# Gate weights of a mixture-of-experts layer on ScalarE and GpSimd instead of VectorE, with all engines' calls reordered

### What is the reference?

```python
def _L0_ffn_ref(x, w_gate, w_in, w_out):
    logits = (xt @ w_gate.T).astype(jnp.float32)
    top_logits, top_idx = jax.lax.top_k(logits, TOP_K)        # TOP_K = 2 of 8
    top_gates = jax.nn.softmax(top_logits, axis=-1)
    gates = (one_hot(top_idx, E) * top_gates[..., None]).sum(axis=1)
    y = jnp.zeros_like(xt)
    for e in range(E):
        h = xt @ w_in[e].T
        y = y + gates[:, e:e + 1] * (h @ w_out[e].T)
```

### What was edited?

VectorE no longer makes the gates: `moe_gate_sum`, `moe_both`, `moe_gate_inv` and `moe_gates` go from its list. ScalarE makes both softmax weights, as exp(-ln(1 + e)) and e times that, and GpSimd multiplies them onto the two one-hot vectors and adds the two. The semaphore `gates_set` counts one-hot, weighted, ready. Beside this the order of calls changes on PE, DVE, ACT and POOL, and the number of `fill` calls goes from 26 to 27. The diff is cut to its core; of the lists of calls it shows the parts around the experts, before the trees and at the end.

```diff
             def moe_one_hot(h):
                 own(h)
-                step(h, V.tensor_tensor(oh[h][:, :, 0:2, :], iota..., topf..., ALU.is_equal))
-            def moe_gate_sum(h):
-                dve.wait_ge(gate_exp[h], 1)
-                step(h, V.tensor_scalar(gate_sum[h][:], gate_e[h][:], 1.0, None, ALU.add))
-            def moe_both(h):
-                own(h)
-                for b in range(G):
-                    i = V.scalar_tensor_tensor(oh[h][:, b, 2, :], oh[h][:, b, 1, :], gate_e[h][:, b:b + 1], oh[h][:, b, 0, :],
-                                               ALU.mult, ALU.add)
-                step(h, i)
-            def moe_gate_inv(h):
-                own(h)
-                step(h, V.reciprocal(gate_inv[h][:], gate_sum[h][:]))
-            def moe_gates(h):
-                own(h)
-                step(h, V.tensor_tensor(gates[h][:], oh[h][:, :, 2, :], gate_inv[h][:].unsqueeze(2).to_broadcast([128, G, E]), ALU.mult))
+                V.tensor_tensor(oh[h][:, :, 0:2, :], iota..., topf..., ALU.is_equal).then_inc(gates_set[h], 1)
 
             def moe_combine(h, e):
                 part4, k = divmod(e, 4)
                 if e == 0:
-                    own(h)
+                    dve.wait_ge(gates_set[h], GS_READY)
...
             def gate(h):                                    # ScalarE
                 act.wait_ge(top_val[h], 1)
                 for b in range(G):
                     i = A(gate_e[h][:, b:b + 1], top[h][:, b, 0:1], ACT.Exp, bias=top[h][:, b, 1:2], scale=-1.0)
+                step(h, i)
+                own(h)
+                step(h, A(gate_w[h][:, :, 1], gate_e[h][:], ACT.Ln, bias=1.0))
+                own(h)
+                step(h, A(gate_w[h][:, :, 0], gate_w[h][:, :, 1], ACT.Exp, scale=-1.0))
+                own(h)
+                for b in range(G):
+                    i = A(gate_w[h][:, b, 1:2], gate_e[h][:, b:b + 1], ACT.Copy, scale=gate_w[h][:, b, 0:1])
                 i.then_inc(gate_exp[h], 1)
...
+            def moe_gates(h):                               # GpSimd
+                pool.wait_ge(gate_exp[h], 1)
+                pool.wait_ge(gates_set[h], GS_HOT)
+                Q.tensor_tensor(oh[h][:, :, 0:2, :], oh[h][:, :, 0:2, :],
+                                gate_w[h][:].unsqueeze(3).to_broadcast([128, G, 2, E]), ALU.mult).then_inc(gates_set[h], 1)
+                pool.wait_ge(gates_set[h], GS_WEIGHED)
+                Q.tensor_tensor(gates[h][:], oh[h][:, :, 0, :], oh[h][:, :, 1, :], ALU.add).then_inc(gates_set[h], 1)
...
                                                             # VectorE's list, around the experts
-            scan_rates(); score_shift(1, 2); leaf_biases(); normalize(0, 1); score_max(1, 3); score_shift(1, 3)
-            moe_top(0); moe_index(0); moe_index_float(0); moe_one_hot(0); moe_gate_sum(0); moe_both(0)
-            score_max(1, 4); moe_gate_inv(0); moe_gates(0); score_shift(1, 4); moe_combine(0, 0); ...
+            scan_rates(); leaf_biases(); normalize(0, 1); score_shift(1, 2); score_max(1, 3); moe_top(0); moe_index(0)
+            score_shift(1, 3); moe_index_float(0); moe_one_hot(0); score_max(1, 4); score_shift(1, 4)
+            moe_combine(0, 0); ...
-            ln_aggr(0); moe_top(1); moe_index(1); moe_index_float(1); moe_one_hot(1); moe_gate_sum(1); moe_both(1)
-            add_biases(); moe_gate_inv(1); normalize(0, 3); moe_gates(1); moe_combine(1, 0); moe_combine(1, 1)
-            moe_combine(1, 2); moe_combine(1, 3); moe_combine(1, 4); moe_combine(1, 5); att_max(0, 0)
-            moe_combine(1, 6); moe_combine(1, 7); ln_stats(1, 2); att_inv(0, 0); ln_aggr(1); normalize(1, 2)
-            att_sum(0, 0); ln_stats(0, 4); ln_aggr(0); ssm_relu(1); ssm_base(1); ssm_dt(1); ssm_dtu(1)
-            normalize(0, 4); ssm_ic(1); ssm_scan(1, 0); ssm_scan(1, 1); tree_bits(0); ssm_scan(1, 2); ssm_scan(1, 3)
+            ssm_sum(0); ln_stats(0, 3); ln_aggr(0); moe_top(1); add_biases(); moe_index(1); moe_index_float(1)
+            normalize(0, 3); moe_one_hot(1); moe_combine(1, 0); moe_combine(1, 1); moe_combine(1, 2)
+            moe_combine(1, 3); att_max(0, 0); moe_combine(1, 4); moe_combine(1, 5); moe_combine(1, 6)
+            moe_combine(1, 7); ln_stats(1, 2); att_inv(0, 0); ln_aggr(1); att_sum(0, 0); normalize(1, 2)
+            ln_stats(0, 4); ln_aggr(0); normalize(0, 4); ssm_relu(1); ssm_base(1); ssm_dt(1); ssm_dtu(1); tree_bits(0)
+            ssm_ic(1); ssm_scan(1, 0); ssm_scan(1, 1); ssm_scan(1, 2); ssm_scan(1, 3); tree_relu(0, 1)
...
                                                             # VectorE's list, at the end
-            att_sum(0, 1); ln_stats(0, 5); att_inv(1, 1); tree_relu(1, 23); ln_aggr(0); normalize(0, 5)
-            tree_values(1); att_sum(1, 1); ln_stats(1, 5); ln_aggr(1); normalize(1, 5)
+            tree_relu(1, 13); att_sum(0, 1); tree_relu(1, 15); ln_stats(0, 5); ln_aggr(0); tree_relu(1, 17)
+            att_max(1, 1); tree_relu(1, 19); tree_relu(1, 21); att_inv(1, 1); tree_relu(1, 23); tree_values(1)
+            normalize(0, 5); att_sum(1, 1); ln_stats(1, 5); ln_aggr(1); normalize(1, 5)
...
                                                             # TensorE's list, experts of half 1 to the trees
-            fill(1, 3, 256); fill(1, 3, 256); ssm_turn(0); turn(1, 2); moe_logits(1); moe_experts(1, 0)
-            fill(1, 3, 256); fill(1, 3, 256); moe_experts(1, 1); fill(0, 1, 256); fill(0, 1, 256); moe_experts(1, 2)
-            fill(0, 1, 256); turn(0, 4); moe_experts(1, 3); att_scores(0, 0); fill(0, 1, 256); att_turn(0, 0)
+            mlp_in(1); mlp_out(1); fold_leaves(); ssm_gather(0, 1); ssm_turn(0); fill(0, 1, 256); turn(1, 2)
+            fill(1, 3, 256); fill(1, 3, 256); moe_logits(1); moe_experts(1, 0); moe_experts(1, 1); moe_experts(1, 2)
+            fill(0, 1, 256); turn(0, 4); att_scores(0, 0); fill(0, 1, 256); moe_experts(1, 3); att_turn(0, 0)
...
-            turn(1, 3); fill(0, 1, 256); ssm_in(1); ssm_rates(1, 0); ssm_inp(1); turn(0, 5); ssm_rates(1, 1)
-            ssm_rates(1, 2); tree_nodes(0); tree_hidden(0, 0); ssm_rates(1, 3); fill(0, 1, 256); tree_hidden(0, 1)
+            fill(0, 1, 256); turn(1, 3); fill(1, 1, 256); fill(0, 1, 256); fill(1, 1, 256); ssm_in(1); turn(0, 5)
+            tree_nodes(0); ssm_rates(1, 0); ssm_inp(1); ssm_rates(1, 1); tree_hidden(0, 0); ssm_rates(1, 2)
+            ssm_rates(1, 3); tree_hidden(0, 1); ...
```

More of the change, by code:

```diff
@@ L163, in decoder @@
         topi = halves("topi", [128, G, 8], U32)
-        gate_e, gate_sum, gate_inv = halves("gate_e", [128, G]), halves("gate_sum", [128, G]), halves("gate_inv", [128, G])
+        gate_e, gate_w = halves("gate_e", [128, G]), halves("gate_w", [128, G, 2])
         oh, gates = halves("oh", [128, G, 3, E]), halves("gates", [128, G, E])
@@ L231, in decoder @@
         TD_BITS, TD_VALUES = 1, 2
+        GS_HOT, GS_WEIGHED, GS_READY = 1, 2, 3
         block = ctx.enter_context(nc.Block())
@@ L601, in tree_leaves @@
                 m.then_inc(hid_used[h], 1)
[L604 to L610, removed]
+            warm_up(); turn(0, 0); fill(1, 3, 0); fill(0, 3, 0); attn0_qkv(0); turn(1, 0); attn0_qkv(1); fill(0, 3, 0)
+            fill(0, 3, 0); fill(0, 3, 0); fill(1, 3, 0); attn0_kv(0); fill(1, 3, 0); attn0_mix(0); ctx_hk(0)
+            ctx_hv(0); attn0_out(0); ctx_ak(0); attn0_kv(1); ctx_av(0); ctx_mk(0); attn0_mix(1); ctx_hk(1); ctx_hv(1)
+            attn0_out(1); turn(0, 1); fold_expert(0, 0); heads_q(0); ctx_ak(1); fold_expert(0, 1); scores(0, 0)
+            ctx_av(1); scores(0, 1); ctx_mk(1); scores_turn(0, 0); scores(0, 2); fold_expert(0, 2); scores_turn(0, 1)
+            scores(0, 3); fold_expert(0, 3); scores_turn(0, 2); scores(0, 4); scores_turn(0, 3); scores(0, 5)
+            turn(1, 1); scores_turn(0, 4); values(0, 0); scores(0, 6); scores_turn(0, 5); scores(0, 7)
             fold_expert(1, 0); scores_turn(0, 6); heads_q(1); fold_expert(1, 1); scores_turn(0, 7); scores(1, 0)
@@ L613, in _ @@
             fold_expert(1, 2); fold_step(); scores_turn(1, 1); scores(1, 3); turn(0, 2); fold_expert(1, 3)
[L614 to L617, removed]
@@ L628, in _ @@
[L628 to L632, removed]
@@ L638, in _ @@
[L638 to L642, removed]
+            moe_logits(0); scores_turn(1, 2); scores(1, 4); moe_experts(0, 0); moe_experts(0, 1); scores_turn(1, 3)
@@ new lines, in _ @@
+            moe_experts(0, 2); moe_experts(0, 3); scores(1, 5); scores_turn(1, 4); values(1, 0); scores(1, 6)
+            turn(0, 3); fill(0, 1, 256); fill(0, 1, 256); ssm_in(0); scores_turn(1, 5); scores(1, 7); ssm_rates(0, 0)
+            ssm_inp(0); ssm_rates(0, 1); scores_turn(1, 6); ssm_rates(0, 2); ssm_rates(0, 3); scores_turn(1, 7)
+            fill(1, 3, 256); values(1, 1); fill(1, 3, 256); fill(1, 3, 256); ssm_gather(0, 0); fill(1, 3, 256)
+            mlp_in(1); mlp_out(1); fold_leaves(); ssm_gather(0, 1); ssm_turn(0); fill(0, 1, 256); turn(1, 2)
@@ new lines, in _ @@
```

(81 more changed lines are left out.)

58 lines of the change are left out of this document (6 added, 52 removed).

### Where does the old version spend its time?

The page is one execution under the profiler, slowest core; times in us unless marked ns, Lnnn a source line. Parts: engine busy times, 40 slices in busy tenths (PEclk is TensorE's granted clock), DMA queues, the critical chain, the costliest instruction groups (busy, mean ns, idle before and its releaser), DMA issues.

```text
span 176.0 us, 3735 instructions; the slowest of 8 cores (173.7 to 176.0 us)
## 1 busy us (share of the span) xinstructions
PE 154.6 (88%) x1080; PEld 117.6 (67%) x1080; DVE 106.2 (60%) x278; ACT 68.1 (39%) x181; POOL 48.4 (28%) x68
## 2 busy tenths in 40 slices
PE   6968989999999996996899587999999999999950
PEld 6748867668666563775555465757678788887940
DVE  0096428878377796597878965979545432132552
ACT  3002442444334814479212227583244532322411
POOL 8255300043001000029511700558241200431400
PEclk9997899999999999699999999999999999999995
DMA  5899999950000000083000000724600007700011
GB/s 88 232 288 325 350 298 373 324 201 6 4 0 0 2 4 0 30 132 112 2 0 6 0 0 30 190 57 128 110 0 4 2 4 113 125 4 2 0 34 30
DMA packets 8931, 15.87 MB, mean 90 GB/s; under 512 B 720, under 2 KB 6640, under 8 KB 8272
## 3 DMA queue, kind: packets, MB, share of 16 engines
q1 hardware_dynamic: 8480, 15.36, 31.5%
q10 hardware_dynamic: 432, 0.27, 0.9%
HBM read 15.08 MB, written 0.56 MB: 89 GB/s over the span
## 4 chain that ended last, share of the span: by engine, by line
PE 66%; DVE 11%; issue 9%; ACT 4%; DMA 4%; POOL 2%; DVEq 1%; ACTq 1%; POOLq 0%
PE bank L569 12%; PE bank L592 8%; PE bank L374 6%; PE bank L418 4%; DMA pack_attn_mix<-in_attn_mix 4%; PE bank L600 3%; PE bank L382 3%; PE bank L299 2%; DVE ln_r L856 2%; PE bank L496 2%; POOL experts L1290 2%; PE bank L394 2%; PE bank L481 2%; PE bank L289 2%; PE bank L447 2%
## 5 line engine op out<-in xcount | busy, mean ns | idle before, releaser
L569 PE MATMUL bank<-xT,trees 128*128 128x256 f32 x96 | 28.6, 385 | 0.6 <-ACT experts L1177 0.5
L1290 POOL TENSOR_TENSOR experts<-experts,pt 128x512 f32<-128x512 f32 x14 | 17.5, 1272 | 35.7 <-DVE experts L891 35.6
L1296 POOL TENSOR_TENSOR experts<-experts 128x256 f32<-128x256 f32 x16 | 10.6, 669 | 33.5 <-ACT experts L1177 19.8
L569 PEld LDWEIGHTS bank<-xT,trees 128*128 128x128 f32 x96 | 16.8, 190 | 3.9 <-issue 2.2
L592 PE MATMUL bank<-experts,trees 128*128 128x256 f32 x64 | 19.3, 385 | 0.0
L891 DVE TENSOR_TENSOR_SCAN experts<-experts,bank 128x512 f32<-128x512 f32 x16 | 18.6, 1205 | 1.0 <-PE bank L496 0.6
L1177 ACT ACTIVATE experts<-bank,pack_scan 128x256 f32<-128x256 f32 x24 | 11.2, 473 | 19.6 <-PE bank L569 12.6
L374 PE MATMUL bank<-kblk,qrow 128*128 128x512 f32 x32 | 16.6, 606 | 0.6 <-DVE qrow L777 0.5
L939 DVE SCALAR_TENSOR_TENSOR experts<-bank,nfb,experts 128x256 f32<-128x256 f32 x16 | 7.6, 481 | 12.5 <-PE bank L569 10.6
L782 DVE TENSOR_REDUCE mx<-bank 128x4 f32<-128x512 f32 x16 | 11.0, 685 | 5.5 <-PE bank L374 5.4
L1062 ACT ACTIVATE pt<-bank 128x512 f32<-128x512 f32 x16 | 9.5, 595 | 11.6 <-PE bank L382 10.4
(11 more groups left out here) (196 smaller groups left out, 288.1 us busy)
## 6 DMA issues: line engine op xcount, KB each, us to landing
experts<-in_experts SPq DMA_DIRECT2D x2, 2048.0 KB, 19.1
trees<-in_trees SPq DMA_DIRECT2D x1, 3072.0 KB, 32.4
copies<-kept_steps SPq DMA_DIRECT2D x8, 256.0 KB, 4.4
experts<-kept_leaves SPq DMA_DIRECT2D x8, 256.0 KB, 6.6
pack_bits<-in_bits SPq DMA_DIRECT2D x1, 864.0 KB, 23.2
pack_heads<-in_heads SPq DMA_DIRECT2D x1, 643.5 KB, 9.5
pack_mlp<-in_mlp SPq DMA_DIRECT2D x1, 521.0 KB, 10.4
pack_scan<-in_scan SPq DMA_DIRECT2D x1, 333.5 KB, 21.5
```

Source lines behind the costliest of these rows:

```text
L569: m = MM(P[h][k % 2][:, 0:T], fw1[:, f, c, :], xT[h][:], start=True, stop=(k >= KEPT))
L1290: Q.tensor_tensor(by_seq(hs[h][u % STATES], T), by_seq(hs[h][u % STATES], T), bc[h][:, T:2 * T].unsqueeze(1).to_broadcast([128, 2, T]), AL ...
```

### How fast was the old version?

| what | before |
|---|---|
| median of 3 runs | 177.52 us (176.67 to 177.74) |
| the profiled execution's own time | 177.55 us |
| its span, slowest core | 176.0 us |
| spans of the eight cores | 173.7 to 176.0 us |
| busy: PE / DVE / ACT / POOL | 154.6 / 106.2 / 68.1 / 48.4 us |
| share of the chain that ended last: PE / DVE / issue / ACT / DMA / POOL | 66 / 11 / 9 / 4 / 4 / 2 % |

### Faster or slower?

Run time went down by 0.81%.

The changed kernel takes 176.05 us (median of 18 runs, 174.66 to 177.06) against 177.43 us before on the same chip (18 runs, 176.22 to 178.3): 0.9919 of the time, 95% interval 0.9890 to 0.9948, that is 1.4 us or 0.8% faster.

What follows compares the result with a forecast made beforehand. TensorE was taken to bound the kernel nearly everywhere, with time to win where it starves; 0.4 + 0.4 + 0.5 + 0.8 + 0.3 = 2.4 us gave 175.1 us, range 172.8 to 177.4 us.

Steps and rivals of the forecast that it cites:

- 0.4 us for half 0 by taking five operations off VectorE: Around the experts, half 0: five small operations per half leave VectorE's chain of waits; estimated 0.4 us won.
- 0.4 us for half 1, the new way just hidden: Around the experts, half 1: 0.4 us won, the ScalarE and GpSimd steps running mostly beside VectorE's score work.
- About 2 us: Gates: estimated length of the new way, two more logarithm and exponential steps, a scaled copy and two GpSimd operations.
- Half 1's values no longer behind half 0's last normalisation, 0.5 us: Tail: the values of half 1's trees stop waiting, 169.34 becomes about 168.8, so 0.5 us at the very end.
- Fewer fills before the transposes of half 0's scan, 0.3 us: Before the transposes of half 0's scan: fewer fills were to win 0.3 us.
- Tree work in the starved stretch, 0.8 us: Before half 0's trees: its fifth normalisation and turn move ahead of half 1's scan preparation; about 0.8 us won.
- Nearly all on the path: Whole kernel: nearly all of the 2.4 us summed from the terms was to shorten the path.
- The rival: Gates with five handoffs take 3 us or more, combines start later in both halves, 178.6 us; slower had chance 0.10.

### Why was the prediction right, and where it was not?

It said 175.1 us, 2.4 us less than before; measured were 176.05 us, 1.4 us less. Direction and range were right; parts of the sum were not. That the time came out near is in part luck: the sum left out a gain, the clock, and a loss, half 1's leaf rows, of 1.4 us on core 4 and about 2 us of the kernel's time.

The main cause of the 0.8%: nearly every core ends earlier (median of the cores in the profiled execution 174.6 us before, 172.0 us after), through two things, and the slowest core passes on only half of it. First, TensorE no longer runs at half clock; this is shown for the cores. Before, in the thin stretch ahead of half 0's scan its clock fell to 0.50, at about 68 to 71 us on six cores of eight. With `fill` calls (matmuls whose result nobody reads) in two waits of the kernel before and nothing else, the cores below a mean clock of 0.985 went from 57% to 5%, and the median of the cores' spans from 174.25 to 173.3 us; the kernel's time was 0.9975 of before, with 1 inside its interval (0.9931 to 1.0019). From half 0's first normalisation to VectorE's last instruction, core 4 of one execution each took 152.54 us before, 151.12 us with the waits filled and 149.94 us with the change: 1.4 of 2.6 us is the clock.

Second, the order of the calls; this is the rest, and no run takes it apart. On core 7, which did not wait for half 1's leaf rows, the same stretch of work took 151.07 us with the waits filled and 149.24 us with the change, 1.8 us less. The gates are not it: with only the gates moved in the kernel before, its time stayed the same (0.9999), and core 4, at full clock there and without waits for leaf rows, took 150.96 us, about what it took with the waits filled. Nor is it the order of the tail by itself: two waits of TensorE there, 0.4 and 1.18 us, became one of 0.68 us, 0.9 us less, but with this order alone in the kernel before the time was 1.0030 of what it had been, and a core without the wait for leaf rows gained nothing (152.56 against 152.57 us, core 0). Which of the other moves brings the 1.8 us, or whether they do so only together, stays open.

Why the kernel got only 1.4 us: the same order of the tail runs half 1's trees in one piece, ahead of the DMA that brings the rows that choose their leaves. TensorE of seven of eight cores waits 0.7 to 2.25 us at 150 us. With that wait taken away (half 1 given half 0's rows, early, and one small store left out) the changed kernel took 173.84 us instead of 176.05 us, 0.9752 of the time before instead of 0.9919. The two ratios were taken beside different runs of the kernel before; by the span of the longest core alone 0.9752 becomes 0.978.

Point by point, by the terms of the prediction:

- *0.4 us for half 0 by taking five operations off VectorE*: about right. From its normalisation to the first combine core 4 took 6.37 us before and 6.05 us after, 0.3 us less; with the gates alone 5.75 us, 0.6 us less. That shorter wait took the half clock away from 68 us, but four cores met it at 98 us instead.
- *0.4 us for half 1, the new way just hidden*: the step that failed. "About 2 us" was 2.45 us, and in half 1 there is no score work on VectorE to hide it: VectorE waits 0.97 us for GpSimd's gates, and from the maxima of the expert logits to the first combine it takes 3.28 us against 3.24 us before. The term is nought. With the gates alone in the kernel before, the time did not move (0.9999 of before).
- *Half 1's values no longer behind half 0's last normalisation, 0.5 us*: that wait fell by 0.50 us as said, from 1.18 to 0.68 us. The other wait in the tail, 0.4 us, was not foreseen; it is gone with the gates alone too, where the tail's order is as before.
- *Fewer fills before the transposes of half 0's scan, 0.3 us*: as said: from the start of the scan's output to that of the residual it takes 1.15 us (core 4, 86.05 to 87.20) against 1.49 us (89.15 to 90.64).
- *Tree work in the starved stretch, 0.8 us*: the order did what was said, as half 0's node bits start 18.0 us behind that same output instead of 22.1 us. Half 1's scan pays for it: from its first scan to the normalisation behind it 18.8 us instead of 17.85 us. What is left of the 0.8 us was not isolated.
- *"Nearly all on the path"*: failed too. The sum was drawn for one core, but the kernel ends with its slowest, and half 1's leaf rows, for which TensorE of no core waited in the profiled execution before, held up seven cores. They were near before: with two `fill` calls more, or with the gates alone, three or four cores of the old order waited for them.
- *Left out*: the clock. The prediction read 1.00 in the trees and in the starved stretch of one core and had no term for the stretch between 64 and 72 us, where the granted clock fell to 0.50 and which took 1.4 us of core 4.

The rival, gates that take 3 us or more and a time of 178.6 us, did not come true: the gates took 2.45 us, and their lateness in half 1 cost that term only.

### What carries over to other kernels?

Look at the granted clock of every slice and every core before pricing a wait: a wait of TensorE can cost twice, once as idle and once as matmuls at half clock behind it, and here filling or shortening one such wait only moved the loss to the next, while filling two took it from nearly all cores, so look at all of them together. When calls are moved together so that an engine stays full, look up for each of them which transfer it needs and how long that took on the slowest core; the time is that of the slowest core, and here a transfer that took 5.1 us on one core and 8.1 us on another ate half of a gain that nearly all of them had. A chain of small operations handed from engine to engine is hidden only where the receiver has other work in just that place.

### What was unexpected in the hardware?

- The same program on eight cores meets the half clock at different places: after the first 60 us, six cores at 68 us, one at 100 us and one nowhere before; four at 98 us and one at 82 and 102 us with the first wait filled; four at 98 us and one at 81 and 101 us with the gates alone. TensorE's share of work does not tell them apart: from 64 to 68 us it was busy for 2.43 of 4 us on cores 4, 6 and 7 alike in the kernel before, and only core 4 then ran at half clock.
- The four loads of leaf rows, 256 KB each, took 5.1 us (median of the four) on the fastest core and 8.1 us on the slowest in the same execution of the changed kernel, after a store of 16 KB that took 1.4 us on both.
